# First attention's group 0 projected two batches ahead, and eight buffers for the final feed-forward's products

## The edit

In the first attention, group 0 of queries and keys of batch i+2 is projected and copied at the end of call i, where group 0 of batch i+1 was done at the start of call i. Inside `scores`, the waits for the row maxima and the exponentials stand after the plain scores instead of before all matmuls. The transposes of the router's input and the work that follows them move from the end of call i (batch i-1) into call i+1 (batch i-2 by its own count), behind the first scores, and input norms move likewise. In the final feed-forward `hb` has eight buffers for four, and the product of step i waits for GpSimd's read of step i-8.

```diff
--- before.py
+++ after.py
@@ -237,7 +237,7 @@
         view([P, 4, 512])
         tmp2 = view([P, 2, D])
 
-        hb = view([P, 4, 512])
+        hb = view([P, 8, 512])
         ab = view([P, 4, 512])
         c1 = view([P, 1, 512], BF16)
         c2 = view([P, 2, 512], BF16)
@@ -564,7 +564,7 @@
 
                     k = i - 4
                     pool.wait_ge(s["d_hh"], k + 1)
-                    pool.tensor_tensor(hsp[:, 1, k % 4, :], hb[:, k % 4, :], hsp[:, 0, k % 4, :],
+                    pool.tensor_tensor(hsp[:, 1, k % 4, :], hb[:, k % 8, :], hsp[:, 0, k % 4, :],
                                        ALU.subtract).then_inc(s["d_hl"], 1)
                 if i < STEPS and u and n in (5, 6):
                     ln_event(base + 2 * (u - 1) + n - 5, cp)
@@ -609,13 +609,13 @@
 
             def attention(i):
                 now, nxt, prev = 0 <= i < NB, 0 <= i + 1 < NB, 0 <= i - 1 < NB
-                if nxt:
-                    query_copies(i + 1, 0)
                 if now:
                     maxima_copy(i)
                 for u in range(8):
                     if now:
                         exponentials(i, u)
+                    if 0 <= i - 2 < NB and u == 0:
+                        next_input_copies(i - 2)
                     if nxt and u in (0, 2, 5):
                         query_copies(i + 1, u // 2 + 1)
                     if prev and u == 1:
@@ -626,8 +626,8 @@
                             input_copy(i + 2)
                 if not now and 0 <= i + 2 < NB:
                     input_copy(i + 2)
-                if prev:
-                    next_input_copies(i - 1)
+                if 0 <= i + 2 < NB:
+                    query_copies(i + 2, 0)
 
             act.wait_ge(s["w_a"], 80)
             for w, wp, scale in ((wq0, wq_p, 0.25), (wk0, wk_p, 1.0), (wv0, wv_p, 1.0), (wo0, wo_p, 1.0)):
@@ -636,7 +636,7 @@
                 act.wait_ge(s[f"w_raw{j}"], 16)
                 act.activation(wpart[:, j, 0, :], raw[:, j, :], ACT.Copy).then_inc(s["f_wh"], 1)
 
-            for i in range(-2, NB + 1):
+            for i in range(-2, NB + 2):
                 attention(i)
                 if i == NB - 1:
                     act.wait_ge(s["a_vps"], NB)
@@ -796,13 +796,13 @@
                 act.wait_ge(s["d_h"], i + 1)
                 if i % 4 == 0 and i:
                     act.wait_ge(s["d_cmp"], i // 4)
-                act.activation(ab[:, i % 4, :], hb[:, i % 4, :], ACT.Abs).then_inc(s["d_abs"], 1)
+                act.activation(ab[:, i % 4, :], hb[:, i % 8, :], ACT.Abs).then_inc(s["d_abs"], 1)
 
             def high_hidden(i):
                 act.wait_ge(s["d_hs"], i + 1)
                 if i >= 4:
                     act.wait_ge(s["d_dn"], i - 3)
-                act.activation(hsp[:, 0, i % 4, :], hb[:, i % 4, :], ACT.Copy).then_inc(s["d_hh"], 1)
+                act.activation(hsp[:, 0, i % 4, :], hb[:, i % 8, :], ACT.Copy).then_inc(s["d_hh"], 1)
 
             silu(0)
             for i in range(STEPS + 3):
@@ -860,11 +860,11 @@
             def project_qk(b, g):
                 if g == 0:
                     pe.wait_ge(s["a_xtl"], b + 1)
-                    if b >= 3:
-                        pe.wait_ge(s["a_xall"], b - 1)
                 else:
                     pe.wait_ge(s["a_q"], 4 * b + g)
                     pe.wait_ge(s["a_k"], 4 * b + g)
+                if g == 1 and b >= 3:
+                    pe.wait_ge(s["a_xall"], b - 1)
                 if g == 2:
                     pe.wait_ge(s["a_v"], b + 1)
                 if g == 3 and b >= 2:
@@ -895,10 +895,6 @@
                     pe.wait_ge(s["a_k"], 4 * nb + (u ^ 1) // 2 + 1)
                     if 8 * nb + u >= 2:
                         pe.wait_ge(s["a_mx"], 8 * nb + u - 1)
-                if b is not None:
-                    if u == 0:
-                        pe.wait_ge(s["a_nm"], b + 1)
-                    pe.wait_ge(s["a_exp"], 8 * b + u)
                 if nb is not None:
                     for r in range(2):
                         diagonals(M[u % 2][:, r * 512:(r + 1) * 512], mask_ts)
@@ -931,6 +927,9 @@
                 if nb is not None:
                     last.then_inc(s["a_sc"], 1)
                 if b is not None:
+                    if u == 0:
+                        pe.wait_ge(s["a_nm"], b + 1)
+                    pe.wait_ge(s["a_exp"], 8 * b + u)
                     for k in range(3):
                         for half in range(2):
                             for r in range(2):
@@ -971,13 +970,20 @@
                 if b + 2 < NB:
                     pe.wait_ge(s["a_q"], 4 * (b + 2) + 3)
                     pe.wait_ge(s["a_k"], 4 * (b + 2) + 3)
+                else:
+                    pe.wait_ge(s["a_xall"], b + 1)
                 for t in range(2):
                     last = project_parts(O[:, t * D:(t + 1) * D], z_p, wo_p, t)
                 last.then_inc(s["a_y"], 1)
 
             def next_input_transposes(b):
                 pe.wait_ge(s["a_xn2"], b + 1)
-                pe.wait_ge(s["a_xtl"], min(b + 4, NB))
+                if b + 2 < NB:
+                    last_group = 4 * (b + 3) + 1 if b + 3 < NB else 4 * NB
+                    pe.wait_ge(s["a_q"], last_group)
+                    pe.wait_ge(s["a_k"], last_group)
+                else:
+                    pe.wait_ge(s["a_yr"], b + 1)
                 transposes(xn_all[:, 2 * b:2 * b + 2, :], O).then_inc(s["a_x2t"], 1)
 
             def router_logits(b):
@@ -991,11 +997,11 @@
                 now, nxt, prev = 0 <= i < NB, 0 <= i + 1 < NB, 0 <= i - 1 < NB
                 if now:
                     maxima_rows(i)
-                if nxt:
-                    project_qk(i + 1, 0)
                 for u in range(8):
                     if nxt or now:
                         scores(i + 1 if nxt else None, i if now else None, u)
+                    if 0 <= i - 2 < NB and u == 0:
+                        next_input_transposes(i - 2)
                     if prev and u == 0:
                         values(i - 1, 1)
                     if nxt and u in (0, 2, 5):
@@ -1010,11 +1016,12 @@
                         values(i, 0)
                     if 0 <= i + 2 < NB and u == 6:
                         input_transposes(i + 2)
-                if prev:
-                    next_input_transposes(i - 1)
+                if 0 <= i + 2 < NB:
+                    project_qk(i + 2, 0)
 
             input_transposes(0)
             pe.wait_ge(s["a_wl"], 4)
+            project_qk(0, 0)
             for i in range(-1, NB + 2):
                 attention(i)
 
@@ -1482,11 +1489,11 @@
                 now, nxt, prev = 0 <= i < NB, 0 <= i + 1 < NB, 0 <= i - 1 < NB
                 if now:
                     maxima_low(i)
-                if nxt:
-                    key_copies(i + 1, 0)
                 for u in range(8):
                     if nxt:
                         maxima(i + 1, u)
+                    if 1 <= i + 2 < NB and u == 0:
+                        input_norm(i + 2)
                     if prev and u == 0:
                         normalise(i - 1, 1)
                     if nxt and u in (0, 2, 5):
@@ -1508,16 +1515,16 @@
                         next_input_norm(i - 1)
                     if now and u == 6:
                         output_low(i, 0)
+                    if 0 <= i - 2 < NB and u == 2:
+                        next_input_low(i - 2)
                     if 0 <= i + 2 < NB and u == 6:
                         input_low(i + 2)
+                    if 0 <= i + 3 < NB and u == 6:
+                        input_stats(i + 3)
                 if nxt:
                     spread_maxima(i + 1)
-                if 0 <= i + 3 < NB:
-                    input_stats(i + 3)
-                if prev:
-                    next_input_low(i - 1)
-                if 0 <= i + 3 < NB:
-                    input_norm(i + 3)
+                if 0 <= i + 2 < NB:
+                    key_copies(i + 2, 0)
 
             input_stats(0)
             input_norm(0)
@@ -1956,9 +1963,9 @@
             def product(i):
                 dve.wait_ge(s["d_sg"], i + 1)
                 dve.wait_ge(s["d_u"], i + 1)
-                if i >= 4:
-                    dve.wait_ge(s["d_hl"], i - 3)
-                dve.tensor_tensor(hb[:, i % 4, :], sgl[i % 2], S[2 + i % 2][:], ALU.mult).then_inc(s["d_h"], 1)
+                if i >= 8:
+                    dve.wait_ge(s["d_hl"], i - 7)
+                dve.tensor_tensor(hb[:, i % 8, :], sgl[i % 2], S[2 + i % 2][:], ALU.mult).then_inc(s["d_h"], 1)
 
             def compare(dst, j, i):
 
@@ -1979,7 +1986,7 @@
                     dve.wait_ge(s["d_hs"], i - 1)
                 ch(dve.tensor_tensor(tally, a, b_, op))
                 ch(dve.tensor_tensor(tally, tally, c, op2))
-                dve.scalar_tensor_tensor(hb[:, i % 4, :], tally, least, hb[:, i % 4, :],
+                dve.scalar_tensor_tensor(hb[:, i % 8, :], tally, least, hb[:, i % 8, :],
```

## What the kernel has to compute

```python
# first attention (16 heads of 16), per batch of 256 tokens
q, k, v = heads(x @ Wq.T), heads(x @ Wk.T), heads(x @ Wv.T)
att = einsum('bhtd,bhsd->bhts', q, k) / sqrt(hd) + causal_mask
z = einsum('bhts,bhsd->bhtd', softmax(att), v)
x = x + layernorm(merge(z) @ Wo.T)
# ... routed experts, mLSTM ...
# final feed-forward
h = silu(x @ w_gate) * (x @ w_up)          # 1024 wide
h = h where |h| is among the 2 largest of its group of 4, else 0
x = x + layernorm(h @ w_down)
```

## Where the time went without the edit

| what | value |
| --- | --- |
| median of 3 runs | 1165.0 us |
| the profiled execution | 1168.37 us, span 1166.6 us |
| TensorE busy (PE) | 904.8 us, 78% of the span |
| VectorE busy (DVE) | 757.4 us, 65% |
| ScalarE busy (ACT) | 384.6 us, 33% |
| GpSimd busy (POOL) | 433.4 us, 37% |
| mean granted TensorE clock | 0.844 of full |
| VectorE in the chain that ended last | 27% of the span |
| TensorE in the same chain | 39% |

### One profiled run, no edit

The page is one execution under the profiler, slowest core; times in us unless marked ns, Lnnn a source line. Parts: engine busy times, 40 slices in busy tenths (PEclk is TensorE's granted clock), DMA queues, the critical chain, the costliest instruction groups (busy, mean ns, idle before and its releaser), DMA issues.

```text
span 1166.6 us, 18958 instructions
## 1 busy us (share of the span) xinstructions
PE 904.8 (78%) x6846; PEld 747.7 (64%) x6846; DVE 757.4 (65%) x1679; ACT 384.6 (33%) x743; POOL 433.4 (37%) x582
## 2 busy tenths in 40 slices
PE   3778877887867874778878849699999886988873
PEld 2656665666646764657666738577778774777762
DVE  3557566766544884686455445777888673778875
ACT  2133232323223312323333234244444452333230
POOL 2022212221214214776666243555554111232332
PEclk9779888998767896998999975567888877999996
DMA  6000000000000022998887432111110000000001
GB/s 234 1 2 10 1 10 11 10 2 11 11 10 10 19 73 62 270 274 272 259 239 230 140 117 99 46 46 32 40 45 18 0 1 1 1 1 19 19 1 36
DMA packets 58300, 78.23 MB, mean 67 GB/s; under 512 B 9682, under 2 KB 50909, under 8 KB 58216
## 3 DMA queue, kind: packets, MB, share of 16 engines
q1 hardware_dynamic: 48360, 58.22, 15.7%
q0 software_dynamic: 9856, 18.92, 5.9%
HBM read 62.40 MB, written 23.07 MB: 73 GB/s over the span
## 4 chain that ended last, share of the span: by engine, by line
PE 39%; DVE 27%; issue 8%; POOL 7%; DMA 7%; ACT 6%; SPq 6%; DVEq 0%; POOLq 0%; ACTq 0%
PE ZO L964 5%; DMA raw<-in_experts 4%; PE ZO L848 4%; PE ZO L850 3%; SPq L350 3%; PE ZO L849 3%; DVE work L1966 2%; PE S L923 2%; POOL attn_w L489 2%; PE T L830 2%; PE S L1171 2%; DVE work L1961 2%; SPq L351 2%; POOL parts L567 2%; PE S L1259 2%
## 5 line engine op out<-in xcount | busy, mean ns | idle before, releaser
L473 POOL DMA_INDIRECT work<-xnd,rows_at x128 | 132.7, 1036 | 74.8 <-issue 36.4
L848 PE MATMUL ZO<-parts 128*128 128x256 f32 x288 | 96.9, 337 | 36.7 <-POOL parts L567 19.0
L431 POOL TENSOR_SCALAR_AFFINE_SELECT work<-work 128x256 f32<-128x256 f32 x128 | 49.2, 409 | 185.1 <-ACT work L596 185.1
L422 POOL TENSOR_SCALAR veps<-mv 128x2 f32<-128x2 f32 x64 | 17.3, 270 | 244.7 <-DVE mv L1374 244.6
L1776 DVE TENSOR_TENSOR work<-work,S 64x256 f32<-64x256 f32 x128 | 54.2, 424 | 82.8 <-ACT work L699 77.9
L1171 PE MATMUL S<-work,raw 128*128 128x128 f32 x512 | 76.7, 296 | 33.2 <-DMA raw<-in_experts 32.9
L1171 PEld LDWEIGHTS S<-work,raw 128*128 128x128 f32 x512 | 65.9, 201 | 44.9 <-DMA raw<-in_experts 44.9
L848 PEld LDWEIGHTS ZO<-parts 128*128 128x128 f32 x288 | 63.5, 220 | 46.7 <-POOL parts L567 22.1
L596 ACT ACTIVATE work<-S 128x768 f32<-128x768 f32 x64 | 51.9, 811 | 119.5 <-PE S L923 119.5
L849 PE MATMUL ZO<-parts 128*128 128x256 f32 x288 | 90.5, 314 | 0.0
L850 PE MATMUL ZO<-parts 128*128 128x256 f32 x288 | 90.2, 313 | 0.0
(11 more groups left out here) (295 smaller groups left out, 2437.1 us busy)
## 6 DMA issues: line engine op xcount, KB each, us to landing
raw<-in_experts SPq DMA_DIRECT2D x128, 192.0 KB
yd<-work SPq DMA_DIRECT2D x64, 256.0 KB, 4.2
raw<-in_ffn SPq DMA_DIRECT2D x2, 1536.0 KB, 7.4
x_sb<-in_x SPq DMA_DIRECT2D x1, 2048.0 KB, 8.4
xnd<-attn_w SPq DMA_DIRECT2D x8, 256.0 KB, 2.1
shd<-work SPq DMA_DIRECT2D x8, 256.0 KB, 2.3
work<-xnd,rows_at POOLq DMA_INDIRECT x128
attn_w<-shd POOLq DMA_DIRECT2D x8, 256.0 KB, 3.2
```

The source lines that it names most:

```text
L431: last = pool.affine_select(out=diagonal, in_=diagonal, compare_op=ALU.is_ge, fill=0.0, base=0, pattern=[[0, 2], [1, P]], channel_multipli ...
L473: pool.indirect_dma_start(xg[:, i % RING, b, :], None, xnd[:], bass.IndirectOffsetOnAxis(ap=rows_at[:, 2 * i + b:2 * i + b + 1], axis=0), ...
L848: pe.matmul(dst, a(0), b(0), start=start, stop=False, skip_group_check=True)
```

## Timing with the edit

Faster: a run takes 3.5% less time than it did.

The kernel after takes 1121.0 us (median of 10 runs, 1118.06 to 1135.35) against 1163.9 us for the kernel before, timed alongside it. The ratio is 0.9653, with a 95% interval of 0.9609 to 0.9697: some 40 us faster.

A forecast was written before the change was run, and what follows sets the result against it. Loops, not one full engine, were taken to pace both stretches. From 1165 us, 26 us in the attention and 10 us in the feed-forward gave 1129, set cautiously at 1131 us; range 1113 to 1149.

The forecast's parts named there:

- 26 us in the first attention: First attention: a net saving of 3.7 us a batch over 7 batch boundaries, 26 us in all.
- 10 us in the final feed-forward: Final feed-forward: eight buffers move VectorE's product wait for GpSimd four steps back; 10 of 18.3 us credited.
- Net 3.7 us a batch: First attention: waits that go, less about 1 us a batch that comes back, times 7 boundaries.
- 4.9 us counted: First attention, TensorE: waits of 11.4 + 8.4 + 4 + 3 = 27 us go over 5.5 batches, 4.9 a batch.
- the first mask matmul's wait for the key copy: First attention, group 0: all 11.4 us go, as group 0 is projected a batch ahead.
- the transposes' 8.4 us for the low input: First attention, line 824: all 8.4 us go, since those transposes move behind the first scores.
- The cover for the exponentials: First attention: plain scores run before the wait for the exponentials, saving 4 of its 8.0 us.
- that for the maxima: First attention, line 945: the 3.7 us wait lies under the new projection; 3 us counted.
- the forecast 1 us a batch: First attention: turned scores wait for the maxima that the projection used to cover, costing about 1 us a batch.
- its 9.8 us for the magnitudes: Final feed-forward: VectorE's wait for magnitudes, 9.8 us, stays beside its own ordered work, limiting the credit to 10 us.
- The strongest way to a loss: First attention: group 0 copies delay turned scores and exponentials 4 to 5 us in 8 batches; about 1170 us, slower 0.04.
- the eight buffers might give nothing: Final feed-forward: no gain, since GpSimd still releases the down projection; part of the 1170 us case, slower 0.04.

## Review

### Why the prediction was right, and what each term did

The prediction forecast 1131 us, within 1113 to 1149, from 26 us in the first attention and 10 us in the final feed-forward. The kernel took 1121.0 us, some 40 us less than before (ratio 0.9653). Both places were right. Of the two terms the feed-forward's was too small, and the attention's counted more waiting time than went; that its 26 us came out even so was partly luck.

**The main cause.** In the first attention, TensorE ends each call's scores before VectorE has reduced and spread the last row maxima, and it needs them next. In the kernel before, the transposes of the router's input filled that gap, and the projection of group 0 stood behind it, directly ahead of the scores that need its copies. The change puts the projection into the gap, where it covers the maxima, while the transposes of the maxima now cover its copies. With the whole change except this one order (the projection again behind the transposes of the maxima), the attention ended at 363.5 us, against 331.7 us with it in a profiled run with the same attention, and 360.2 us before; TensorE then stood 22.5 us, in six waits up to 4.2 us, for the spread maxima between 100 and 310 us. The rest of the 40 us is the feed-forward's product buffers: their change alone took the last stage from 184.9 to 170.2 us.

**Attention, the size.** Net 3.7 us a batch, 26 us in all, was forecast as waits that go (4.9 us counted, less "about 1", would be 3.9). What went is read from TensorE over the whole attention, from 30 us to its end, which holds about 2850 matmul records each time. First the kernel before, then the attention part alone, the whole change with five product buffers, and the whole change (window, length, busy time of PE, PEld, DVE, ACT, POOL, clock, DMA):

```profile
30.00:360.20 330.20, 255.05 (x2851) 199.97 (x2851) 200.41 (x436) 95.50 (x175) 74.88 (x175) 0.82 0.02 8
30.00:334.70 304.70, 248.35 (x2849) 197.61 (x2847) 200.22 (x436) 94.51 (x175) 79.38 (x175) 0.85 0.03 8
30.00:331.70 301.70, 246.05 (x2851) 194.88 (x2849) 200.25 (x436) 94.84 (x175) 79.68 (x175) 0.86 0.03 8
30.00:341.40 311.40, 255.03 (x2855) 202.84 (x2853) 200.36 (x436) 94.45 (x175) 79.63 (x175) 0.83 0.02 8
```

TensorE's idle time fell from 75.2 us to 56.4, 55.7 and 56.4 us: 19 us, the same in all three executions. Its busy time for the same work was 6.7, 9.0 and 0.0 us less, at mean granted clocks of 0.85, 0.86 and 0.83 against 0.82. So the waits brought 19 of the forecast 26 us, and less busy time, which goes with the higher granted clock and which the forecast didn't count, 0 to 9 us more, for a stage that was 25.5, 28.5 and 18.8 us shorter. No run shows whether the change itself raises that clock or whether it scatters: the attention of before, in the kernel with the eight buffers alone, had 0.81, 257.0 us busy and 74.0 us idle.

**Attention, the step that was wrong.** The prediction said that the first mask matmul's wait for the key copy (11.4 us between 100 and 310 us) "goes, as group 0 is projected a batch ahead", and that the transposes' 8.4 us for the low input go too. Group 0 isn't projected a batch earlier: it moved from just behind the transposes of the maxima, at the start of a call, to just ahead of them, at the end of the call before. The chain project, copy, score is still there, shortened by little more than those transposes. With the attention part alone 5.7 us of the 11.4 were left, and the low input cost 10.0 us, paid by the projection instead of the transposes. The cover for the exponentials was forecast at 4 of 8.0 us and gave 3.1 (to 4.9); that for the maxima at 3 of 3.7 us and gave 0.6. Against that, the forecast 1 us a batch that the turned scores would wait for the maxima didn't come: 1.0 us in one wait, and the kernel before had as much.

**The three moves apart.** TensorE's idle time over the whole attention tells them apart better than the times do: 56 us with all three. With the projection's old place it was 78.1 us, more than the 75.2 us of before, and the kernel took 1151.4 us, against 1146.5 us with the old attention altogether. So without the projection's new place the other two moves gained nothing together. With the waits ahead of the plain scores again it was 65.3 us, and the kernel took 1134.4 us, with the 8.0 us for the exponentials back. With the transposes back at the end of the call it was 62.5 us, with 6.3 us of waits for their copies, and the kernel took 1127.6 us. These two are worth some 9 and 6 us of idle time behind the projection's move; by the times their intervals overlap with that of the whole change. The waits' move with the other two undone wasn't run.

**Feed-forward, the term that was undersized.** VectorE's product waited 18.3 us in 12 pieces for GpSimd to have read the product four steps before; 10 of it were credited and 14.5 were saved, 184.9 to 170.4 us. The prediction kept back the rest for VectorE's own ordered work and its 9.8 us for the magnitudes, and had noted that TensorE was busy 37.25 of 40 us. The first two didn't grow: the 9.8 us are 9.8 us after, and VectorE was busy 137.39 us before and 139.37 us after. TensorE's 93% was the share of one stretch of 40 us; over the whole stage it was busy 143 of 184.9 us before, 77%, and 141 of 170.4 us after. The Trainium skill, Perfetto Trace Analysis, section Identifying the Most-Contended Engine, says that the busy share of matmuls is a bad measure of how near they are to their peak; no run here tests that. Its section Optimization Strategy says that the same gap repeating on an engine can mean too few buffers. The trace agrees: a fifth buffer alone gave a last stage of 170.3 us.

**The other side.** The strongest way to a loss was that the copies of group 0 stand ahead of the maxima in ScalarE's and VectorE's queues and delay the turned scores by 4 to 5 us. TensorE's waits for the low maxima came to 1.0 us in all between 100 and 310 us, so it didn't happen. It was also said that the eight buffers might give nothing, as GpSimd still releases the down projection. TensorE's waits for GpSimd there did stay, but fell from 19.0 to 10.8 us. By the issue order, a step's down projection stands five steps behind its gate and up matmuls, so the buffer's wait is met before that one; this is read from the code, and no run isolates it.

### What to carry to other kernels

Where an engine must wait for a reduction of its own last output, look for independent work that can stand exactly there, and before moving anything away from such a gap ask what will fill it: here two sensible moves without the third gave no gain. Ask of each wait which data it is for, and who else needs them: the 8.4 us for the low input only changed their payer. When a diff says "ahead", count in the issue order what passes what; a move across one instruction group is worth about that group and the wait beneath it, not a batch. For a ring of buffers compare the longest single wait with the time of one step: 2.3 us against (1134.4 - 981.7) / 31 = 4.9 us from product to product pointed to one more buffer, and in this one case that was enough. When two traces of a stage differ in length, split the difference into idle and busy time of the engine over the whole stage: a window that cuts batches at its edges holds different work in each trace.

### What the hardware showed that was not expected

Code that no kernel touched, from the end of the attention to the first product, took 621.5, 628.1, 618.1, 614.8, 617.9, 621.6, 618.2 and 614.5 us in the eight profiled executions, a spread of 13.6 us, nearly as much as the feed-forward's whole gain. The last stage took 184.9 and 185.0 us with four buffers and 170.2 to 170.4 us with more. So the single stage tells a difference that the whole time blurs.

The same attention ended at 341.4, 334.7 and 331.7 us in three executions. TensorE's idle time over the whole attention agrees within 0.7 us (56.4, 56.4 and 55.7); its busy time was 255.0, 248.4 and 246.1 us, and the mean granted clock orders them, 0.83, 0.85 and 0.86. Taken from 95 to 315 us only, it doesn't (0.84, 0.88, 0.86). A piece of the chain that ended last in the profiled execution of the kernel after shows where such time goes. It is the beginning of a projection of group 0 behind its wait for the low input (start, length):

```profile
179.55 0.61 DVE parts L1415
180.21 0.58 PE ZO L848
180.79 0.22 PE ZO L849
181.01 0.21 PE ZO L850
```

A matmul of 256 columns advances the chain by 0.21 us here and by 0.12 us in the projection of the next group, at 191.5 us in the same trace: the two levels of 1.2 and 2.4 GHz. The granted clock was 0.50 from 180.21 to 183.16 us and 1.00 from 191.04 to 192.70 us. What the engine did before the slow stretch was to stand 2.0 us for line 1415; before the fast one it ran value matmuls without a pause for 4.4 us. No wait of TensorE between 100 and 310 us was longer than 2.6 us in this execution, and yet the mean granted clock from 95 to 315 us was 0.84. The Trainium skill, TensorE: Matmul & The Clock Gate, section A second HAM failure mode: psum-queue depth-cycling, tells of another kernel in which short idles between groups of matmuls made the clock swing between its two levels. The trace agrees that it swings with short idles alone; why one execution swings more than another of the same code, no run here shows.
